# Attention heads: value products of four steps in one burst

### Which function is being tuned?

```python
q = (x @ Wq).reshape(b, t, h, dh).transpose(0, 2, 1, 3)
k = (x @ Wk).reshape(b, t, h, dh).transpose(0, 2, 1, 3)
v = jnp.einsum('bthe,btek->bhtk', wv, xv)
scores = jnp.einsum('bhid,bhjd->bhij', q * scale, k)
probs = jax.nn.softmax(scores, axis=-1)
attn = jnp.einsum('bhij,bhjd->bihd', probs, v)
```

### What was edited?

The value products now come behind the scores of every fourth step (steps 1 and 5 of each eight) and take four steps at once, 5 to 2 steps back; before they came behind every second step and took the two steps 3 and 2 back.

```diff
                         scores(this, t)
-                    if t % 2 == 1:
-                        for u in (t - 3, t - 2):
+                    if t % 4 == 1:
+                        for u in range(t - 5, t - 1):
                             if u < 0 and before:
                                 values(before, NS + u)
                             elif u >= 0 and this:
                                 values(this, u)
```

### What does the profiler show before the change?

How to read it: one execution, slowest core, us unless ns; L and a number is a source line. 1 busy time by engine, 2 the same in 40 slices (tenths; PEclk the granted TensorE clock), 3 DMA queues, 4 the chain that set the end, 5 groups by cost and what they waited for, 6 DMA issues and landing times. The chain is left out here.

```text
span 2869.7 us, 50289 instructions
## 1 busy us (share of the span) xinstructions
PE 2253.8 (79%) x17983; PEld 1183.4 (41%) x17983; DVE 1928.2 (67%) x2612; ACT 924.2 (32%) x1483; POOL 1485.3 (52%) x874
## 2 busy tenths in 40 slices
PE   6518999999999999999989999567818879875282
PEld 5303444444444444444444444343315744354171
DVE  3387888888888888888888788244644567245134
ACT  3303434434443444344334343221221200221151
POOL 1134777777877777788777775410127500021404
PEclk9958999999999999999999999778958989996596
DMA  1100000000000000000000000210032200002212
GB/s 53 39 8 1 1 1 1 2 1 1 2 1 1 12 27 1 1 1 2 1 1 2 1 1 10 82 51 3 0 64 67 48 7 0 9 2 78 67 49 71
DMA packets 105872, 55.33 MB, mean 19 GB/s; under 512 B 49409, under 2 KB 100287, under 8 KB 105663
## 3 DMA queue, kind: packets, MB, share of 16 engines
q1 hardware_dynamic: 103615, 48.26, 6.4%
q0 software_dynamic: 2048, 4.20, 0.5%
HBM read 27.13 MB, written 20.97 MB: 17 GB/s over the span
## 5 line engine op out<-in xcount | busy, mean ns | idle before, releaser
L736 ACT ACTIVATE attention_heads_probs<-attention_heads_ps_s 128x1024 f32<-128x1024 f32 x512 | 524.0, 1024 | 793.3 <-PE attention_heads_ps_s L631 789.4
L787 DVE TENSOR_REDUCE attention_heads_m_parts<-attention_heads_ps_mp 128x2 f32<-128x1024 f32 x512 | 623.9, 1219 | 195.9 <-PE attention_heads_ps_mp L613 194.1
L642 PE MATMUL attention_heads_ps_o<-attention_heads_probs,attention_heads_v 128*64 128x512 f32 x2048 | 504.7, 615 | 0.0
L630 PE MATMUL attention_heads_ps_s<-attention_heads_qhh,attention_heads_khl 128*128 128x512 f32 x1024 | 464.8, 454 | 0.5 <-ACT attention_heads_probs L736 0.5
L631 PE MATMUL attention_heads_ps_s<-attention_heads_qlm,attention_heads_kh 128*128 128x512 f32 x1024 | 411.6, 402 | 0.0
L894 POOL TENSOR_TENSOR attention_heads_sum_p<-attention_heads_sum_p,attention_heads_probs 128x1024 f32<-128x1024 f32 x128 | 355.5, 2777 | 13.0 <-ACT attention_heads_probs L736 1.1
L613 PE MATMUL attention_heads_ps_mp<-attention_heads_khl,attention_heads_qhh 64*128 64x512 f32 x512 | 260.5, 509 | 107.5 <-DVE attention_heads_m_parts L787 104.7
L908 POOL TENSOR_TENSOR attention_heads_pool_tmp<-attention_heads_o_n,keep_o 128x1280 f32<-128x1280 f32 x58 | 137.6, 2372 | 309.9 <-DVE attention_heads_o_n L820 309.9
L613 PEld LDWEIGHTS attention_heads_ps_mp<-attention_heads_khl,attention_heads_qhh 64*128 64x128 f32 x512 | 95.8, 187 | 448.1 <-DVE attention_heads_m_parts L787 347.5
L802 DVE TENSOR_TENSOR attention_heads_sum_d<-attention_heads_sum_d,attention_heads_probs 128x1024 f32<-128x1024 f32 x128 | 279.3, 2182 | 1.6
L613 PE MATMUL attention_heads_ps_mp<-attention_heads_kh,attention_heads_qhh 64*128 64x512 f32 x512 | 260.5, 509 | 0.0
(11 more groups left out here) (353 smaller groups left out, 3172.0 us busy)
## 6 DMA issues: line engine op xcount, KB each, us to landing
zo_dram<-big SPq DMA_DIRECT2D x8, 640.0 KB, 3.3
attention_output_zo_in<-zo_dram SPq DMA_DIRECT2D x16, 320.0 KB, 2.9
attention_heads_qlm<-attention_heads_m_rows SPq DMA_DIRECT2D x256, 0.5 KB
xs_dram<-route_tokens_zeros SPq DMA_DIRECT2D x1, 2560.0 KB
experts_x_in<-xs_dram SPq DMA_DIRECT2D x40, 64.0 KB, 1.8
ys_dram<-experts_y SPq DMA_DIRECT2D x40, 64.0 KB, 1.6
memory_attention_x_in<-L_attn_out_dram SPq DMA_DIRECT2D x16, 128.0 KB, 2.1
x_dram<-attention_inputs_x_n SPq DMA_DIRECT2D x16, 128.0 KB, 1.8
```

What stands on the lines that cost most here:

```text
L630: pe.matmul(ps_s[:, t % 2, a, :], khl[head.s][:, keys], qhh[:, block(qb)], start=True, stop=False)
L642: last = pe.matmul(ps_o[a * DH:(a + 1) * DH, :], v[head.s][:, 2 * j + a, :], probs[:, j, a, :], start=j == 0, stop=j == STEPS - 1)
L736: act.activation(probs[:, j], ps_s[:, t % 2], ACT.Exp).then_inc(exp_done, 1)
L787: dve.tensor_reduce(m_parts[:, q, 2 * half:2 * half + 2], ps_mp[:], AX.X, ALU.max).then_inc(mp_free, 1)
```

### How fast was the old version?

| what | value |
|---|---|
| time, median of three runs | 2867.92 us (2867.15 to 2876.66) |
| profiled execution, its own time | 2871.4 us |
| its span in the profile | 2869.7 us |
| TensorE busy, whole span | 2253.8 us, 79% |
| VectorE busy, whole span | 1928.2 us, 67% |
| ScalarE busy, whole span | 924.2 us, 32% |
| GpSimd busy, whole span | 1485.3 us, 52% |
| TensorE busy, 800 to 1000 us | 185.15 of 200 us |
| VectorE busy, 800 to 1000 us | 167.30 of 200 us |
| granted TensorE clock, 400 to 1800 us | 0.97 to 0.98 |
| maxima (L613) waiting for their reduction (L787), 400 to 1500 us | 62.8 us in 104 waits, the longest 2.3 us |

### Faster or slower?

New time over old: 1.0469, so slower.

The changed kernel takes 3003.06 us (median of four runs, 2992.2 to 3023.36) against 2869.39 us before in the same comparison: a ratio of 1.0469, with a 95% interval of 1.0404 to 1.0535. It is slower by about 134 us. The profiled execution took 3011.32 us, its span 3009.6 us.

The account below looks back on a forecast made before the run. TensorE, busy for about 92%, was taken to bound the attention stage. About 4.0 us of stall, less 1.5 already there and 0.5 saved, gave +2.0 us a block, +130 us over 64: 2998 us, between 2930 and 3065.

Parts of the forecast that it names:

- The saving: Two bursts fewer per block of eight steps, 0.2 to 0.25 us each beside the products: 0.5 us a block.
- The wait behind step 6's addition: At step 6 VectorE needs 5.2 us, TensorE's steps 6 and 7 last less: a stall of 1.3 to 1.9 us.
- The wait behind step 2's join: At step 2 the join of 2.64 us makes VectorE need 5.7 us: 1.8 to 2.4 us of stall.
- A further half microsecond of waiting: At step 4 of a block, a further half microsecond of stall stays.
- The term that was not in the sum: TensorE's clock; the prediction gave no term or size for it.
- The rival: VectorE's additions run short with GpSimd's work spread thinner, only switches count: 2837 us; faster by over 0.5% had 0.09.

### Why the time came out as predicted, and which terms did not

The kernel is slower by 134 us (ratio 1.0469), and the main cause is one wait. A block is eight steps, 0 to 7, and there are 64 blocks; each step begins with a product for the row maxima, called its maximum. VectorE's second addition of a block lies between the reductions of steps 6 and 7, the maxima have one buffer, and step 7 no longer has value products to cover the addition. TensorE's idle time ahead of the following maximum, that of step 0, rose from 0.20 to 1.75 us a block, about 99 us over 64 blocks. With the addition moved to the time of the burst and nothing else changed in the program, 102 us came back (2901.5 us), with a clock that rose a little too; the same move in the kernel before gave only 18 us. The forecast was 2998 us. That it came within 5 us of the measured 3003 is in part luck: one of its terms was too large, another was missing, and they offset each other.

**The saving.** It was put at 0.5 us a block, for two bursts fewer. A burst of two steps took 1.87 us before the next maximum could start, one of four 3.58 us, so leaving a burst costs 0.16 us beside its products. Entering one costs a further 0.09 us (0.32 us from the last scores to the first value product, where scores follow one another after 0.23): 0.25 us per burst saved, 0.5 us a block. This term was right.

**The wait behind step 6's addition.** It was put at 1.3 to 1.9 us ahead of step 0 and measured 1.75 us. The place and the size hold, but by another sum: the addition took 2.69 us on average, not the 2.14 us that the sum had from the rows of before. With only step 7 losing its values it took 2.11 us, the wait was 1.15 us and the loss only 25 us. The length of that addition goes with GpSimd's work. The first addition of a block, made while GpSimd is idle, takes 1.21 us in every kernel; the second, where it stands behind step 6 with GpSimd busy for 95% of its time or more, 2.1 to 3.0 us on average; the reduction of the maxima stays at 1.22 us in all of them. The Trainium skill says in "SBUF — State Buffer", section "Who interferes with whom", that an addition of two tensors in SBUF contends with GpSimd's reads and that a reduction on this chip does not; the traces agree, by these numbers.

**The wait behind step 2's join.** The join is the addition that brings VectorE's and GpSimd's sums together. Its wait was put at 1.8 to 2.4 us ahead of step 4, the largest term. Measured were 1.20 us, and the kernel before had 0.95 us of it already. The step that failed took the join's length, 2.64 us, from the rows of before: in the changed kernel the join's own wait for GpSimd fell from 1.11 to 0.32 us and its length from 2.53 to 1.98 us (means over the whole span). A further half microsecond of waiting was to stay at step 4; ahead of steps 5 and 6 there were 0.04 and 0.00 us. So the rise in waiting came to 1.70 us a block and not the 2.5 us of the sum.

**The term that was not in the sum.** TensorE's clock, which has a level of 2.4 and one of 1.2 GHz, was put at nothing. With 1.70 us of waiting added and 0.5 us saved, the measured 2.05 us leave 0.85 us a block, about 54 us in all. The granted share in stretches of 200 us was 0.97 to 0.98 before and 0.91 to 0.96 after. The scores' matmuls rose from 454 and 402 to 469 and 415 ns on average and the maxima's from 509 to 524 ns, as a part of them ran at the lower level; the busy time of these three groups rose by 37 us. The other 17 us of the remainder were not traced to an instruction. That added work in a wait brings the clock and the time back was shown in another kernel: with only step 3 losing its values it took 2922 us at a granted share of 0.94 to 0.99 in the stretches of 200 us from 400 to 1600 us; with four useless matmuls put into the wait ahead of step 4 it took 2880 us at 1.00 in all of them. "TensorE: Matmul & The Clock Gate" in the Trainium skill, section "What's actually happening", says that the throttled state is the default and activity releases it; the trace agrees, as added activity alone restored the clock. For the changed kernel the 0.85 us remain a remainder, and how they divide over the steps is not settled: with six useless matmuls at the end of step 7 nearly all slow scores of step 0 went, but the time stayed at 3014 us, with longer waits and more slow matmuls in step 4.

**The rival.** Shorter additions, which would have let the saving win, did not come: the additions grew, and only the join and the final sum of its two halves got shorter.

Taking the values from steps 3 and 7 together cost 134 us, from step 7 alone 25 us and from step 3 alone 45 us. The remaining 64 us belong to the two together. The wait ahead of step 0, with its longer addition, is 0.60 us longer than where step 7 alone has lost its values, which is 38 us over 64 blocks; where the other 26 us lie stays open.

### What carries over to other kernels?

A longer burst on the bounding engine saves switches, but it also leaves steps with less work between two handshakes of a single buffer; for each such step, add up what the other engine must do from one handshake to the next before the saving is counted. If the work that covered such a step is gone, move the other engine's extra work into the burst's own time instead of undoing the burst. And price a new wait on TensorE twice: by its length, and by the matmuls behind it, which in these runs were often at the lower clock.

### What did the runs show of the hardware that was not expected?

- Matmuls ran at the lower clock behind waits of only one to two microseconds. In the kernel where only step 3 had lost its values, behind a wait of 1.89 us, a maximum's matmul took 0.79 us instead of 0.50 and a scores' one 0.63 instead of 0.40, and a step with a burst lasted 7.1 us instead of 5.2. With four matmuls more in each block, put into such a wait, the granted share was 1.00 from 400 to 1600 us.
- The same addition of 128 x 1024 elements took 1.22 us where it started ahead of GpSimd's next operation, and 2.71 us on average where GpSimd was already at work, as it was in 61 of the changed kernel's 64 blocks. With the addition moved behind the reduction of step 5, GpSimd was busy for 71% of the addition's time and it still took 1.22 us in every block, so what counted in these runs was not the overlap alone.
